# Routing by tagged rows: weighted expert outputs sent to two tables, rows turned two steps ahead, another order of the hashing and of the start of the joint stage

**Profiler page.** How to read it: one execution, slowest core, us unless ns; L and a number is a source line. 1 busy time by engine, 2 the same in 40 slices (tenths; PEclk the granted TensorE clock), 3 DMA queues, 4 the chain that set the end, 5 groups by cost and what they waited for, 6 DMA issues and landing times.

```text
span 806.5 us, 12388 instructions
## 1 busy us (share of the span) xinstructions
PE 677.3 (84%) x4283; PEld 315.1 (39%) x4283; DVE 529.6 (66%) x1109; ACT 525.2 (65%) x813; POOL 127.5 (16%) x145
## 2 busy tenths in 40 slices
PE   5797867987712369989886999999999999999996
PEld 2365545765511223322221333333333334444442
DVE  3989867756516575465633767666676678776775
ACT  5755545766700049999985878878878876565553
POOL 2623216740046510000000000000000000000000
PEclk9889979999975559999996999999999999999999
DMA  7500000121121121112100000000000000000000
GB/s 227 155 1 1 1 7 34 50 76 41 41 55 36 32 86 40 40 41 79 41 1 4 1 1 1 1 1 1 1 1 14 1 1 1 0 14 0 1 13 15
DMA packets 29573, 23.31 MB, mean 29 GB/s; under 512 B 2325, under 2 KB 25288, under 8 KB 29512
## 3 DMA queue, kind: packets, MB, share of 16 engines
q1 hardware_dynamic: 27464, 18.32, 7.5%
q0 software_dynamic: 2048, 4.20, 1.9%
HBM read 16.22 MB, written 6.29 MB: 28 GB/s over the span
## 4 chain that ended last, share of the span: by engine, by line
PE 47%; issue 7%; ACT 6%; DVE 4%; POOLq 0%; POOL 0%; DVEq 0%; ACTq 0%
PE pb L2552 17%; PE pb L2071 11%; PE pb L2572 9%; PE pb L2065 5%; ACT ex_scores L1881 5%; PE pb L1611 2%; PE pb L2053 1%; DVE w1l L1925 1%; DVE moe L1348 1%; PE pb L1482 1%; DVE w1h L1924 0%; PE pb L2427 0%; DVE x L1920 0%; PE pb L1473 0%; DVE fd_hl L2517 0%
## 5 line engine op out<-in xcount | busy, mean ns | idle before, releaser
L1881 ACT ACTIVATE ex_scores<-pb 128x1024 f32<-128x1024 f32 x256 | 244.1, 1037 | 47.3 <-PE pb L2065 45.9
L2071 PE MATMUL pb<-ex_scores,va 128*32 128x512 f32 x1024 | 141.0, 624 | 0.0
L2552 PE MATMUL pb<-xh,w1h 128*128 128x512 f16 x256 | 97.1, 379 | 1.3 <-DVE xl L2355 0.5
L2552 PE MATMUL pb<-xh,w1l 128*128 128x512 f16 x256 | 97.1, 379 | 0.0
L2552 PE MATMUL pb<-xl,w1h 128*128 128x512 f16 x256 | 97.1, 379 | 0.0
L2517 DVE TENSOR_TENSOR fd_hl<-ex_scores,fd_hh 128x512 f16<-128x512 f32 x128 | 87.2, 681 | 0.1
L2065 PE MATMUL pb<-qT,kT 32*128 32x512 f32 x512 | 66.9, 512 | 18.2 <-ACT ex_scores L1881 11.9
L2480 ACT ACTIVATE fd_hh<-ex_scores 128x512 f16<-128x512 f32 x128 | 79.7, 622 | 1.6 <-DVE ex_scores L2500 1.5
L2505 DVE SCALAR_TENSOR_TENSOR ex_scores<-ex_scores,pb 128x512 f32<-128x512 f32 x61 | 41.9, 687 | 56.1 <-ACT ex_scores L2474 55.9
L2468 ACT ACTIVATE ex_scores<-pb 128x512 f32<-128x512 f32 x67 | 40.0, 597 | 51.9 <-PE pb L2552 51.9
L2500 DVE SCALAR_TENSOR_TENSOR ex_scores<-pb,ex_scores 128x512 f32<-128x512 f32 x67 | 46.3, 691 | 34.7 <-PE pb L2552 27.3
(11 more groups left out here) (316 smaller groups left out, 1148.9 us busy)
## 6 DMA issues: line engine op xcount, KB each, us to landing
raw<-in_L_ffn_w_dram SPq DMA_DIRECT2D x16, 256.0 KB, 5.9
at_raw<-in_L_ffn_Wg_dram SPq DMA_DIRECT2D x8, 256.0 KB, 2.7
at_raw<-in_L_ffn_Wu_dram SPq DMA_DIRECT2D x8, 256.0 KB, 3.2
at_raw<-in_L_ffn_Wd_dram SPq DMA_DIRECT2D x8, 256.0 KB, 3.8
sent_rows<-upto SPq DMA_DIRECT2D x1, 1536.0 KB
x<-in_L_attn_x_dram SPq DMA_DIRECT2D x4, 256.0 KB, 3.2
out_dram<-moe SPq DMA_DIRECT2D x4, 256.0 KB, 2.3
returned_rows<-w_k SPq DMA_DIRECT2D x3, 256.0 KB, 2.3
```

What stands on the lines that cost most here:

```text
L1881: nc.scalar.activation(ex_of(u)[:, 2 * pair:2 * pair + 2, :], slot(n), ACT.Exp).then_inc(exp_done, 1)
L2071: last = nc.tensor.matmul(ps[h * AUG:(h + 1) * AUG, :], va[:, G % 2, kt, h, :], ex_of(u)[:, h, :], start=(kt == 0), stop=(kt == GT - 1))
L2552: last = nc.tensor.matmul(ps, lhs[:, bass.ds(e, 1), w], rhs[:, x], start=(i == 0), stop=(i == 2))
```

**Starting point.**

- median of 3 runs (lowest, highest): 806.7 us (804.09, 807.6)
- the profiled execution: its own time, its span: 808.26 us, 806.5 us
- busy in the span: PE, DVE, ACT, POOL: 677.3, 529.6, 525.2, 127.5 us
- 180 to 200 us: PE, DVE, ACT busy: 14.91, 12.84, 13.83 of 20 us
- 200 to 230 us: PE, DVE, ACT, POOL busy: 20.06, 14.44, 15.16, 0.91 of 30 us
- 230 to 260 us: PE, DVE, ACT, POOL busy: 4.87, 13.14, 0.60, 20.93 of 30 us
- 260 to 300 us: PE, DVE, ACT, POOL busy: 17.06, 26.84, 7.45, 17.04 of 40 us
- 530 to 800 us: PE busy: 268.63 of 270 us

**Reference program.**

```python
# second block
scores = softmax(xt @ wg); topv, topi = top_k(scores, 2); topv /= sum(topv)
pos = place of the row in its expert's list (all first choices, then all second ones)
valid = pos < 512                       # capacity = 2 * 2048 / 8
gate = topv * valid
disp[topi, pos] += xt                   # rows of 128 channels
h = relu(disp @ w1 + b1); y = h @ w2 + b2
out = sum over k of gate[k] * y[topi[k], pos[k]]
# third block, by heads
qk = hidden @ qk_w.T + qk_b; v = hidden @ v_w.T + v_b
xk = qk * (0.75 / largest norm of the head)
hq = [unit(qk), 0, 0] @ hash_a >= 0
hk = [xk, 0.5 - |xk|^2, 0.5 - |xk|^4] @ hash_a >= 0
probs = softmax(qk qk^T / sqrt(8) + where(hq == hk, 0, -10000)); ctx = probs @ v
# fourth block
for wg, wu, wd in the 8 experts: acc += (silu(x @ wg) * (x @ wu)) @ wd
```

**Patch.** A row of the table of tokens grows from 128 to 132 words: the token's number, the code of its first choice and its two weights stand behind its channels. The expert step reads them (`tags`), scales its output rows by the weight in four instructions, and GpSimd stores them by four indirect stores to one of two tables, that of first or of second choices, at the token's row. The tables are zeroed at the start, and two plain loads per chunk bring them back. Rows of an expert are turned ahead of the step before theirs instead of in it. Both chunks of the first sequence are collected and normed together, the hash terms stand in another order, and the keys' sides are made ahead of the queries'. In the attention the read of the switch `large` stands earlier, the split of the last expert's weights stands elsewhere, and the last block begins in unit 1 instead of 3 of the joint stage.

```diff
+        sp.dma_start(g.returned[0:whole * P, :].rearrange("(a p) c -> p a c", p=P),
+                     resting[:, 0:C].rearrange("p (a c) -> p a c", a=1).broadcast_to([P, whole, C])).then_inc(w_in, 16)
...
-        nc.vector.tensor_copy(from_row, place).then_inc(routed, 1)
         dve.wait_ge(egap_ready, 1)
 
         link(nc.vector.tensor_scalar(esum[:, :], egap[:, :], 1.0, None, ALU.add))
         link(nc.vector.reciprocal(wk[:, 0, :], esum[:, :]))
         link(nc.vector.tensor_tensor(wk[:, 1, :], egap[:, :], wk[:, 0, :], ALU.mult))
+        nc.vector.tensor_scalar(g.rows[:, :, WEIGHTS:WEIGHTS + TOPK].rearrange("p t k -> p k t"), wk[:, :, :], 1.0 / W_SCALE, None,
+                                ALU.mult).then_inc(routed, 1)
...
-        pool.wait_ge(routed, ROWS_BACK)
+        pool.wait_ge(routed, TAGGED)
...
-    def gather(pool, c, tiles):
-        for i in tiles:
-            for k in range(TOPK):
-                t = c * TPC + i
-                nc.gpsimd.indirect_dma_start(
-                    out=g.collected[c][:, i, k, :], out_offset=None, in_=g.returned[:, :],
-                    in_offset=bass.IndirectOffsetOnAxis(ap=from_row[:, k, t:t + 1], axis=0)).then_inc(g.collected_in[c % 2], 16)
+                    in_=g.rows[:, t, :], in_offset=None).then_inc(scattered, 16)
+
+    def tags(dve, j, sent):
+
+        link = chain(dve, g.dve_step, g.dve_steps)
+        token, code = sent[:, :, TOKEN], sent[:, :, FIRST_CODE]
+        first, second = sent[:, :, WEIGHTS], sent[:, :, WEIGHTS + 1]
+        nc.vector.tensor_scalar(is_first[:, j, :], code, float(E - DENSE - j), None, ALU.is_equal)
+        nc.vector.scalar_tensor_tensor(out=is_empty[:, j, :], in0=token, scalar=0.0, in1=aside[:, j, :],
+                                       op0=ALU.is_equal, op1=ALU.mult)
+        link(nc.vector.tensor_tensor(weight[:, j, :], first, second, ALU.subtract))
+        nc.vector.tensor_tensor(weight[:, j, :], weight[:, j, :], is_first[:, j, :], ALU.mult)
+        nc.vector.tensor_tensor(is_empty[:, j, :], is_empty[:, j, :], token, ALU.add)
+        link(nc.vector.tensor_scalar(row[:, j, :], is_first[:, j, :], -float(N + 1), float(N + 1), ALU.mult, ALU.add))
+        nc.vector.tensor_tensor(weight[:, j, :], weight[:, j, :], second, ALU.add)
+        link(nc.vector.tensor_tensor(back_row[:, j, :], row[:, j, :], is_empty[:, j, :], ALU.add))
+
+    def send_back(pool, j, outs, done):
+        for i in range(TPC):
+            nc.gpsimd.indirect_dma_start(
+                out=g.returned[:, :], out_offset=bass.IndirectOffsetOnAxis(ap=back_row[:, j, i:i + 1], axis=0),
+                in_=outs[:, i * C:(i + 1) * C], in_offset=None).then_inc(done, 16)
...
         for j in range(SPARSE):
-            sp.wait_ge(out_used, FULL + j + 1)
-            sp.dma_start(g.returned[j * CAP:(j + 1) * CAP, :].rearrange("(t p) c -> p t c", p=P),
-                         cm.expert_out[j % 2].rearrange("p (t c) -> p t c", t=TPC)).then_inc(returned_in[j % 2], 16)
...
+        for c in range(NC):
+            if c >= 2:
+                sp.wait_ge(g.collected_in[c % 2], 16 * TOPK)
+            for k in range(TOPK):
+                lo = k * (N + 1) + 1 + c * CH
+                sp.dma_start(g.collected[c][:, k, :, :], g.returned[lo:lo + CH, :].rearrange("(t p) c -> p t c", p=P)
+                             ).then_inc(g.collected_in[c % 2], 16)
...
+    def turned_in(q, part):
+
+        if part == 0:
+            return (q + 2 - FULL, q + 3 - FULL) if FULL <= q + 2 < FULL + 2 else (0, 0)
+        return (q + 3 - FULL, q + 4 - FULL) if FULL + 2 <= q + 3 < STEPS else (0, 0)
...
     def low_sent(dve, j):
+        dve.wait_ge(sent_in, 16 * (j + 1))
+        ro.tags(dve, j, cm.dispatched[j % 3])
         dve.wait_ge(sent_h_ready, j + 1)
...
-            nc.vector.tensor_scalar(cm.expert_out[j % 2], out_bank(q), 1.0 / W_SCALE, None, ALU.mult).then_inc(out_used, 1)
+            for i in range(TPC):
+                last = nc.vector.tensor_scalar(cm.expert_out[j % 2][:, i * C:(i + 1) * C], out_bank(q)[:, i * C:(i + 1) * C],
+                                               ro.weight[:, j, i:i + 1], None, ALU.mult)
+            last.then_inc(out_used, 1)
...
             pj.collect(dve, 0)
             pj.stats(dve, 0)
+            pj.collect(dve, 1)
+            pj.stats(dve, 1)
             pj.norm(dve, 0)
+            pj.norm(dve, 1)
             pj.take_qkv(dve, 0, 0, pb[:, 7, :])
             pj.take_qkv(dve, 0, 1, pb[:, 0, :])
-            pj.collect(dve, 1)
-            pj.stats(dve, 1)
-            pj.reduce_terms(dve, 0)
-            pj.norm(dve, 1)
+            pj.norms(dve, 0)
             pj.take_qkv(dve, 1, 0, pb[:, 2, :])
             pj.take_qkv(dve, 1, 1, pb[:, 3, :])
-            pj.reduce_terms(dve, 1)
+            pj.hashes(dve, 0)
+            pj.norms(dve, 1)
             pj.longest_tokens(dve, 0)
+            pj.hash_terms_here(dve, 1)
             pj.longest_heads(dve, 0, pb[:, 7, :])
+            pj.hashes(dve, 1)
             pj.scales(dve, 0)
+            pr.first_k(dve)
             pj.take_scales(dve, 0, pb[:, 7, :])
             pj.bits_first(dve, 0)
             pj.bits_last(dve, 0)
+            pr.last_k(dve)
+            pr.first_q(dve)
             pj.lift(dve, 0, pb[:, 7, :])
-            pr.prepare(dve, 0)
+            pr.last_q(dve)
...
-            for i in range(TPC):
-                t = c * TPC + i
-                last = nc.vector.scalar_tensor_tensor(
-                    out=g.moe[:, t, :], in0=g.collected[c][:, i, k, :], scalar=g.gate_down[:, TOPK + k, t:t + 1],
-                    in1=g.moe[:, t, :], op0=ALU.mult, op1=ALU.add)
-            link(dve)(last)
+            link(dve)(nc.vector.tensor_tensor(g.moe[:, rows, :], g.moe[:, rows, :], g.collected[c][:, k, :, :], ALU.add))
...
-    BEGIN = 3
+    BEGIN = 1
...
         for G in range(HG):
             first_half(G)
+            if G == 2:
+                large = rescued.load(dve)
             second_half(G)
...
     def joint_vector(dve):
         following.norm_in_stats(dve, 0)
         following.norm_in(dve, 0)
+        split_low(dve, E - 1)
         following.copy_x(dve, 0, side_ps)
         following.high_x(dve, 0)
         following.low_x(dve, 0)
-        split(dve, E - 1)
```

More of the change, by code:

```diff
@@ L29 @@
 ROWS = SPARSE * CAP
+TAGS = 4
+TOKEN, FIRST_CODE, WEIGHTS = C, C + 1, C + 2
+BACK = TOPK * (N + 1)
 HEADS = 16
@@ L646, in tensor @@
         tokens.logits(pe, 3)
-    halves = lambda buf: [buf[:, i * CH:(i + 1) * CH].rearrange("p (t c) -> p t c", t=TPC) for i in range(2)]
-    stage.dispatched = [hx[:, 0, :, :], hx[:, 1, :, :]] + halves(aS) + halves(bS)
+    whole = TPC * (C + TAGS)
+    stage.dispatched = [buf[:, 0:whole].rearrange("p (t c) -> p t c", t=TPC)
+                        for buf in (hx[:, :, :, :].rearrange("p a t c -> p (a t c)"), aS, bS)]
     stage.expert_out = [w_k2[:, :], w_v2[:, :, :].rearrange("p k c -> p (k c)")]
-    stage.collected = [buf[:, 0:T].rearrange("p (t k c) -> p t k c", t=TPC, k=TOPK) for buf in (hT, hT2)]
+    stage.collected = [buf[:, 0:T].rearrange("p (k t c) -> p k t c", t=TPC, k=TOPK) for buf in (hT, hT2)]
     stage.sync = sync
@@ L657, in mixing, with route @@
     return stage
-def route(nc, g, a, ctx):
+def route(nc, g, a, ctx, pj):
     stage = Shared()
@@ L694, in route @@
     to_row = part(rest, 0).bitcast(mybir.dt.uint32)
-    from_row = g.gate_down[:, 2 * TOPK:3 * TOPK, :].bitcast(mybir.dt.uint32)
-    stage.weight = weight = g.gate_down[:, TOPK:2 * TOPK, :]
+    aside = sb("aside", [P, SPARSE, TPC])
+    word = lambda buf, i: buf[:, :, :].rearrange("p t e -> p (t e)")[:, i * SPARSE * TPC:(i + 1) * SPARSE * TPC].rearrange(
+        "p (j t) -> p j t", j=SPARSE)
+    is_first, is_empty, weight, row = (word(tied, i) for i in range(4))
+    back_row = word(rest, 3).bitcast(mybir.dt.uint32)
+    stage.weight = weight
     gT = xT[0:E, :]
     pb = g.pb
-    resting = upto[:, :, :, :].rearrange("p e k t -> p (e k t)")[:, 0:C]
+    resting = upto[:, :, :, :].rearrange("p e k t -> p (e k t)")[:, 0:C + TAGS]
     turn_ps = pb[:, 0, :]
@@ L713, in route @@
     routed = sem("ro_routed")
-    GAP, SENT_ROWS, ROWS_BACK, GATES = range(1, 5)
+    GAP, PLACES, TAGGED, GATES = range(1, 5)
     egap_ready = sem("ro_egap_ready")
@@ L735, in gpsimd @@
         nc.gpsimd.memset(ones[:, :], 1.0).then_inc(consts_ready, 1)
+        nc.gpsimd.iota(g.rows[:, :, TOKEN:TOKEN + 1], pattern=[[P, NT], [0, 1]], base=1, channel_multiplier=1,
+                       allow_small_or_imprecise_dtypes=True).then_inc(consts_ready, 1)
+        nc.gpsimd.iota(aside[:, :, :], pattern=[[CAP, SPARSE], [P, TPC]], base=BACK - BACK // TOPK, channel_multiplier=1,
+                       allow_small_or_imprecise_dtypes=True).then_inc(consts_ready, 1)
         nc.gpsimd.memset(resets[:, :, :], 1.0).then_inc(consts_ready, 1)
@@ L907, in beside_vector @@
             take_bias(dve, q)
-    stage.scatter, stage.gather, stage.scattered = scatter, gather, scattered
```

(107 more changed lines are left out.)

95 lines of the change are left out of this document (49 added, 46 removed).

**Forecast.** From about 175 to 300 us it took chains between engines in fixed order as the bound, no engine full. Terms 5 + 4 + 4 + 5 + 3 + 4 - 2 = 23 us, less 3 for overlap, gave 787 us, range 775 to 800.

**Outcome.** The edit saved 3.6% of the run time.

The changed kernel takes 777.1 us (median of 3 runs, 774.7 to 779.3) against 806.7 us: faster, ratio 0.964 with a 95% interval of 0.958 to 0.970, or 29.6 us less. Forecast were 787 us and a range of 775 to 800.

A forecast was written before the change was run, and what follows sets the result against it.

The forecast's parts named there:

- Turning rows ahead: Expert steps: TensorE's 9.3 us of waits for the split go, VectorE pays perhaps 2 us a step; 5 us gained.
- The way to the other side: Expert steps: tags and four outputs make VectorE the limit, GpSimd's stores lag; about 812 us; chance of slower 0.07.
- Rows back after the last expert: After the last expert: VectorE's 14.4 us wait for the first gather becomes about 10 us; 4 us gained.
- Adding: Adding the returned rows: sixteen operations of 0.42 us become four of about 0.7 us; 4 us gained.
- Norming both chunks together: After adding: hides one wait for the projection, longest 4.1 us, and one for GpSimd's power; together 5 us gained.
- Hashes and sides: On the way to the scores: hash terms and sides fill waits; 3 us gained.
- Start of the joint stage: Attention: the earlier switch, the moved split and two extra steps win about 4 us at the joint stage's start.
- Scatter 2 us later: Ahead of the expert steps: the scatter starts about 2 us later, behind the weights; a loss.
- The 3 us taken off for overlap: Whole sum: 3 us subtracted from the 23 us of gains for what overlaps.

**Why the kernel became faster, and where the prediction was off.**

The main cause is the chain on VectorE from the first expert rows that come back to the last side of the first scores. It took 48.9 us and takes 33.4, which is 15.4 of the 29.8 us that the stages behind the scatter lost. It needs two parts of the change together, the weighted stores and the new order. With the stores in the old order, all else of the change kept, the chain took 45.9 us and the kernel 791.2; with the new order on the old gathers, 43.1 us and 790.8. In the old order the second chunk's rows lie there unused while VectorE waits for the first chunk's projection; in the new order on the old gathers the second wait for the projection is gone, but VectorE waits 7.8 us for the second chunk's rows in its place. Only where the rows of both chunks arrive together and are normed together is neither wait there.

The prediction held that no engine is full between 175 and 300 us, so that what is cut from the chains there reaches the end nearly whole. That held: the expert steps lost 5.8 us, the wait for their rows 2.1, the chain 15.4, the first attention 3.2 and all behind it 3.2, and the medians 29.6 us. It summed 23 us and took 3 off for overlap, to 787 us; the direction and the mechanism were right, and the gain was forecast 9.6 us too small. Term by term:

- **Turning rows ahead, 5 us: measured 5.8, by other numbers.** From the first store of the scatter to the last scaled output of the experts it took 100.4 us and takes 94.6. TensorE's waits for the split of the rows into two halves fell from 9.3 to 2.4 us, not to nothing, and tags and outputs cost less than the 2 us a step that were supposed: between the first and the last scaled output it was 32.7 us before, 26.2 in the change, and 25.4 with neither tags nor weighted outputs (the gathers put back). The 26.2 us repeat in all three other kernels with these steps. What lies ahead of the first output does not: it is 67.0 us before, 67.2 to 67.3 in three of these four and 65.2 in the fourth, where TensorE waits 2.5 us for the first scattered rows instead of 3.7 to 3.9. So the 5.8 us could have come out some 2 us larger in another execution. The prediction put the least time of a step at ScalarE's 6 us; ScalarE is busy for 5.2 to 5.4 us of one. A middle step took 7.75 us, of which TensorE was busy for 5.88; it now takes 5.8, and by the profile TensorE is busy all through it.
- **The way to the other side: VectorE as the limit of the expert steps, 812 us.** The tags do lengthen the steps where rows are turned in the step: with the turning put back alone a step took 8.7 us, 1.0 more than before the change, the expert stage 106.3 us and the kernel 789.1. But VectorE was busy for only 6.0 of the 8.7 us: it was the place of the tags ahead of the split for which TensorE waits that cost time, and not a full VectorE. Turning ahead takes them off this path. VectorE is now busy for 5.7 of 5.8 us in the middle steps, and TensorE doesn't wait for it there. For its 812 us the prediction gave no sum; twelve us lost in the steps, with its other terms outside them (14 us gained, 3 off for overlap), come to about 808.
- **Rows back after the last expert, 4 us: measured 2.1, mis-sized.** The prediction counted four stores. But the last two outputs are scaled 3.0 us apart and four stores take 5.0 us, so GpSimd is still at the fifth expert's when the sixth's are due: these begin 2.5 us after their output, where it is 0.3 us for each of the first four experts. The last output is scaled at 216.5 us, the last store issued at 223.7, the first rows added at 228.8.
- **Adding, 4 us: measured 3.0.** Before, the two chunks took 2.3 and 3.5 us, less than the sixteen times 0.42 that were counted, as operations in a row overlap; now 1.4 each. Of the 3.0 us, 2.0 come with the stores alone; the rest needs the pairing, and stands once more in the next term.
- **Norming both chunks together, 5 us: measured 8.4, mis-sized.** With the chunks paired but hashes and sides in the old order the chain took 37.4 us. The pairing takes away a pair of waits for the projection (9.8 to 3.9 us), about 1 us of waits for the power that GpSimd raises for the norm, a wait of 0.5 us for hash products, and 0.9 us by which the second adding was slowed beside GpSimd's product of q with the hash weights.
- **Hashes and sides, 3 us: measured 4.0** (37.4 against 33.4 us).
- **Start of the joint stage, 4 us: measured about 2 (1.8 to 2.4)** from the end of the chain to the end of the kernel, where with the attention of before put back alone it is 413.2 us and in the change 410.8 (411.4 at most in the three others with this attention and the stores). By the times, 779.5 against 777.1 us, it can't be told from nothing.
- **Scatter 2 us later: measured 0.3.** From the same comparison, that of the first choices with their maximum, to the first store it is 10.3 us before and 10.7 after; the four small operations for the weights are short.
- **Left out by the prediction:** the stretch of the first attention, in which the second sequence's rows are added, fell from 138.4 to 135.2 us, 2.5 us of it with the attention of before as well. Adding is cheaper there too (1.4 for 2.3 us a chunk), and the granted clock is 1.00 in the second 10 us, where it was 0.85; the two were not separated. With the gathers put back it took 141.7 us.
- **The 3 us taken off for overlap** were not there.

Two differences of the profiles are not put down to the change. The first store of the scatter comes 3.7 us earlier, but in kernels with the same code ahead of it it came between 121.9 and 125.9 us; the granted clock of the first 50 us was 0.97 in the two earliest and 0.90 to 0.93 in the others. And of the 3.2 us behind the start of the joint stage (the second sequence's attention together with the last block), 1.5 remain with the old attention put back; in the first 32 us there the clock was 0.83 in the profile before and 0.90 and 0.91 in these two, which could account for it, but was not tried.

**What to carry to other kernels.**

Ask of a new order whether its data can be there in time, and of earlier data whether the order uses them: alone, the order brought 5.8 and the stores 3.0 of the 15.4 us that the chain behind the experts lost. Put indirect transfers behind each producer instead of behind the last one, and count the backlog of the issuing engine at the end, where producers come faster than it can issue. Work added to an engine is nearly free only as long as its consumer doesn't wait for the same engine: with the consumer's input made one step ahead, tags and weighted outputs cost 0.8 us between the first and the last output here; left in the step, the tags cost 1.0 us in each.

**What the runs showed of the hardware.**

An indirect transfer of 128 rows of 512 bytes keeps GpSimd busy for 0.96 us in most cases, and 0.30 us pass before the next, in either direction; a store lands 2.2 us after its issue, and a plain load of 256 KB that follows 3.8 us after its own (medians of the kernel after):

```profile
hT<-returned_rows SPq DMA_DIRECT2D x4, 256.0 KB, 3.8
...
returned_rows<-w_k,rest POOLq DMA_INDIRECT x12, 2.2
```

The Trainium skill, in "Perfetto Trace Analysis" (DMA Instruction — SWDGE (GPSIMD)), says that the end which a profile shows for a DMA of GpSimd is that of making its descriptors, and not that of moving the data; the trace agrees, 0.96 us of issue against 2.2 us to landing. The Trainium skill's "DMA: Bandwidth & Descriptors" (Anatomy of one DMA — SWDGE (gpsimd) path) fits a DMA of GpSimd as 2.0 us plus its bytes over 436,000 a microsecond; for 64 KB that is an estimate of 2.15 us, close to the 2.2 of this trace.

GpSimd's elementwise product can hold up VectorE. In the change, VectorE's copy of 128x32 elements took 1.28 us beside the product, and 0.20 us where GpSimd was idle; it ended when the product did. Where VectorE's product of q with itself (128x512) started just ahead of GpSimd's product, at 242.2 us, it was the other way round: VectorE's took the 0.69 us that it takes with GpSimd idle, and GpSimd's took 1.77 us. First GpSimd's timeline, then VectorE's, of the kernel after:

```profile
279.90 1.38 POOL L1384 TENSOR_TENSOR ctx<-q,pj_bcast 128x512 f32<-128x512 f32 x1 [9.11 <-DVE v L1436]
```

```profile
255.99 0.20 DVE L1654 COPY ks<-kbit 128x32 f32<-128x32 f32 x1
...
280.07 1.28 DVE L1589 COPY ks<-kbit 128x32 f32<-128x32 f32 x1
```

The Trainium skill, in "Trainium Architecture — The Big Picture" (What this means for kernel authors), says that of the engines only VectorE and GpSimd contend for SBUF, by a port pair that one of them locks for itself; the trace agrees in that the copy stands until the product is done.
